# Maxima and exponentials of a score row block in two chunks, of three banks and one bank, instead of three

**Profile.** How to read it: one execution, slowest core, us unless ns; L and a number is a source line. 1 busy time by engine, 2 the same in 40 slices (tenths; PEclk the granted TensorE clock), 3 DMA queues, 4 the chain that set the end, 5 groups by cost and what they waited for, 6 DMA issues and landing times.

```text
span 122.6 us, 1929 instructions
## 1 busy us (share of the span) xinstructions
PE 111.4 (91%) x584; PEld 93.7 (76%) x584; DVE 88.8 (72%) x255; ACT 66.0 (54%) x145; POOL 50.5 (41%) x51
## 2 busy tenths in 40 slices
PE   5959989979999999999999998969998969999990
PEld 5739967939989889899988897848876658888850
DVE  2478967817759949595669993998999958765442
ACT  4354998378197182918593235329955265634400
POOL 2240913099946606230360240283443447466400
DMA  3999799940024000000000000000000000020002
GB/s 90 317 367 282 279 415 407 409 190 16 0 36 165 0 0 0 0 0 0 5 0 0 0 3 0 0 0 5 0 0 0 0 0 5 0 86 0 5 3 86
DMA packets 4067, 9.71 MB, mean 79 GB/s; under 512 B 852, under 2 KB 2520, under 8 KB 4056
## 3 DMA queue, kind: packets, MB, share of 16 engines
q1 hardware_dynamic: 3768, 9.45, 21.2%
q10 hardware_dynamic: 288, 0.13, 0.4%
HBM read 9.06 MB, written 0.52 MB: 78 GB/s over the span
## 4 chain that ended last, share of the span: by engine, by line
PE 55%; DVE 18%; DMA 13%; issue 5%; ACT 4%; POOL 2%; DVEq 1%; ACTq 0%; SPq 0%
PE ps_x L970 15%; DMA cT<-in_ctxT 11%; PE ps_x L954 8%; PE ps_s L900 6%; PE ps_s L902 6%; PE ps_s L901 6%; DMA x_sb<-in_x 2%; PE ps_x L1049 2%; DVE y L690 2%; PE ps_x L1070 2%; POOL rstd L367 2%; PE ps_x L1072 2%; PE ps_x L1069 2%; DVE probs L797 2%; PE ps_x L991 2%
## 5 line engine op out<-in xcount | busy, mean ns | idle before, releaser
L970 PE MATMUL ps_x<-pT,cN 128*128 128x256 f32 (+1 forms) x104 | 26.9, 381 | 0.2
L420 POOL TENSOR_TENSOR z_lo<-probs,z_hi 128x512 fp32r<-128x512 f32 x11 | 14.3, 1297 | 14.3 <-ACT z_hi L519 14.3
L970 PEld LDWEIGHTS ps_x<-pT,cN 128*128 128x128 f32 (+1 forms) x104 | 17.7, 190 | 2.0 <-issue 0.7
L954 PE MATMUL ps_x<-ident,probs 128*128 128x128 f32 (+1 forms) x104 | 16.1, 274 | 0.5 <-ACT probs L456 0.5
L646 DVE TENSOR_REDUCE chunk_max<-ps_s 128x1 f32<-128x800 f32 (+2 forms) x21 | 14.3, 706 | 2.8 <-PE ps_s L902 2.6
L797 DVE TENSOR_TENSOR probs<-probs,ps_s 128x512 f32<-128x512 f32 (+1 forms) x17 | 11.0, 654 | 6.9 <-PE ps_s L902 5.1
L456 ACT ACTIVATE probs<-ps_s,neg_max 128x800 f32<-128x800 f32 (+2 forms) x21 | 14.6, 708 | 2.3 <-DVE neg_max L652 2.2
L367 POOL TENSOR_TENSOR rstd<-vareps,neghalf 128x2 f32<-128x2 f32 (+1 forms) x7 | 6.3, 901 | 22.8 <-DVE vareps L614 22.7
L468 ACT COPY pT<-ps_x 128x512 f32<-128x512 f32 x16 | 9.4, 585 | 11.6 <-PE ps_x L954 11.5
L513 ACT ACTIVATE probs<-ps_s 128x512 f32<-128x512 f32 (+1 forms) x19 | 10.9, 578 | 8.4 <-PE ps_s L902 8.2
L900 PE MATMUL ps_s<-yT_hi,w_hi 128*128 128x512 f32 x36 | 14.8, 412 | 0.5 <-DVE probs L797 0.5
(11 more groups left out here) (128 smaller groups left out, 222.3 us busy)
## 6 DMA issues: line engine op xcount, KB each, us to landing
cN<-in_ctxN SPq DMA_DIRECT2D x4, 768.0 KB
cT<-in_ctxT SPq DMA_DIRECT2D x3, 800.5 KB, 11.4
w_raw<-in_w1T SPq DMA_DIRECT2D x1, 576.0 KB, 11.4
w_raw<-in_w3T SPq DMA_DIRECT2D x1, 576.0 KB, 12.4
w_raw<-in_w2T SPq DMA_DIRECT2D x1, 576.0 KB, 3.7
out_T<-xnT SPq DMA_DIRECT2D x4, 128.0 KB, 1.8
cT<-in_ctxT SPq DMA_DIRECT2D x1, 400.0 KB, 3.7
x_sb<-in_x SPq DMA_DIRECT2D x2, 128.0 KB, 3.3
```

Of the source, the lines that this page charges most:

```text
L420: nc.gpsimd.tensor_tensor(z_lo[:, k, :], z[i % Z_RING], z_hi[:, k, :].bitcast(F32), ALU.subtract).then_inc(s_zlo, 1)
L954: ins = nc.tensor.transpose(ps_t[0:rows(t), g % 2, o:o + P], probs[:, b % 2, qt, t * P:t * P + rows(t)], ident[:, :])
L970: ins = nc.tensor.matmul(ps_o[:, 0:SEQ], cN[0:r, b, t * D:(t + 1) * D], pT[0:r, g % PT_RING, n * SEQ:(n + 1) * SEQ], start=(t == 0), stop= ...
```

**Starting point.**

| | before |
|---|---|
| time, median of 3 runs | 123.57 us (123.25 to 125.37) |
| profiled execution: its time, its span | 124.3 us, 122.6 us |
| PE (TensorE) busy | 111.4 us, 91% |
| DVE (VectorE) busy | 88.8 us, 72% |
| ACT (ScalarE) busy | 66.0 us, 54% |
| POOL (GpSimd) busy | 50.5 us, 41% |
| TensorE busy from 10.0 to 26.5 us | 15.05 of 16.50 us |
| TensorE busy from 26.5 to 58.7 us | 31.93 of 32.20 us |
| TensorE busy from 58.7 to 72.0 us | 13.30 of 13.30 us |
| TensorE busy from 72.0 to 100.0 us | 24.76 of 28.00 us |
| chunk maxima (L646): count, busy, mean | 21 on `ps_s`, 14.3 us, 706 ns |
| exponentials (L456): 800, 400, 401 elements, mean | 932, 591, 599 ns |

**Computes.**

```python
# cross-attention; keys, values from ctx_1024 (4, 1601, 128)
Q = einsum('bsd,ed->bse', layernorm(x), Wq); K = einsum('bsd,ed->bse', ctx, Wk); V = einsum('bsd,ed->bse', ctx, Wv)
x = x + tanh(g_xattn) * einsum('bqk,bkd->bqd', softmax(einsum('bqd,bkd->bqk', Q, K)), V)
# 16 experts (hidden 64) in 4 groups, top 4 by sigmoid scores in the 2 best groups, plus one shared expert
h = layernorm(x)
x = x + tanh(g_ffn) * (sum_e w_e(h) * (silu(h @ w1_e.T) * (h @ w3_e.T)) @ w2_e.T + shared(h))
```

**Patch.** The chunks of a row block are banks 0 to 2 (1200 scores) and bank 3 (401), instead of banks 0 and 1, bank 2, bank 3. Everything that loops over the chunks follows: the first load of `cT`, the casts, the low parts, the signals, the maxima and the exponentials. TensorE's order of products stays as it was, but for `query(1)`, which comes after three banks instead of two; `score(b, qt, 0)` waits for the exponential of all three banks before its first product.

```diff
-CHUNK_BANKS = ((0, 1), (2, 2), (3, 3))
+CHUNK_BANKS = ((0, 2), (3, 3))
...
             cT_high(0, 1)
-            cT_high(0, 2)
             move_x(1)
...
             cT_low0(1)
-            cT_low0(2)
...
                     chunk_maximum(b, qt, 0)
                     if b == 0 and qt == 0:
                         q_low(1)
-                    chunk_maximum(b, qt, 1)
                     for g in before:
                         move_pair(g)
...
                         norm_y(b - 2)
-                    chunk_maximum(b, qt, 2)
+                    chunk_maximum(b, qt, 1)
                     maximum(b, qt)
...
                     score(b, qt, 0)
                     if b == 0 and qt == 0:
                         query(1)
-                    score(b, qt, 1)
                     for g in before:
                         unit(g)
...
                         logits(0)
-                    score(b, qt, 2)
+                    score(b, qt, 1)
                     for n, g in enumerate(after):
                         unit(g)
```

**Predicted.** TensorE, busy almost without a gap from 26.5 to 72 us, was taken as the bound; -0.1 us for casts, +0.3 for the release, about +0.1 for the hold gave 0.3 us slower: 123.85 us, between 122.9 and 125.0.

**Outcome.** The kernel now needs 1.8% more time.

The changed kernel takes 1.0183 of the time of the kernel before (95% interval 1.0152 to 1.0214), about 2.2 us more; the interval does not tell whether that is over or under 2%. Its median is 127.33 us (125.72 to 130.02, 4 runs) against 123.82 us (123.25 to 125.37, 4 runs).

What follows compares the result with a forecast made beforehand.

Steps and rivals of the forecast that it cites:

- the slack: Before the casts of batch 2: ScalarE's 2.31 us wait for the context swallows the first row blocks' delay of some tenths.
- The second step that failed: Starts of row blocks other than the seventh: a little more room, so each should lose under 0.1 us.
- The late release: Seventh row block's start: the third bank lengthens the exponential by 0.34 us, so the scores start 0.3 us later.
- a longer hold of VectorE: Ahead of the seventh row block: tiny VectorE operation held 0.7 us longer by GpSimd's subtraction; likely share about 0.1 us.
- The landing of batch 2: Context load before the casts of batch 2: its landing can shift either way by half a microsecond.
- The 0.1 us that two casts save: Casts of batch 2: two instead of three take perhaps 0.1 us less of 1.72 us, the one gain on the path.

**Why the prediction was wrong.**

**The main cause.** The slowdown comes from the pieces in which the context is loaded, cast and split, which the same constant widened along with the maxima and exponentials, and mostly from those of batch 0: the first load of `cT`, its cast and its low part. With maxima and exponentials in two chunks and every load, cast and low part back in three pieces, the kernel took 1.0029 of the time before (interval 0.9994 to 1.0065); with only batch 0's back, 1.0079 (1.0052 to 1.0105); with the change whole, 1.0183. By difference, about 1.0% goes to the wide pieces of batch 0, 0.5% to those of the later batches, 0.3%, not clear of noise, to the chunks themselves. The split between the batches is less sure than the sum. With two more warm-up products the changed kernel took 1.0248 (1.0182 to 1.0315), and 1.0153 (1.0106 to 1.0199) with the later pieces narrow, which gives the later pieces 1.0%, by intervals that overlap. No run took the load, the cast and the low part of batch 0 apart.

**Where it shows.** The first rows of x land up to 1 us earlier or later from one execution to the next, so starts are counted here from the first statistics of x. "Changed" is the changed kernel with two more warm-up products, in an execution of 125.31 us; the others are the kernel before and two with maxima and exponentials in two chunks, one with the pieces of all batches in three, one with those of batch 0 alone.

| us after the first statistics of x | before | all pieces in three | batch 0 in three | changed |
|---|---|---|---|---|
| first statistics, from the span's start | 3.74 | 3.16 | 3.19 | 3.10 |
| first score | 5.81 | 5.82 | 5.82 | 6.74 |
| fifth row block's scores | 25.95 | 25.90 | 26.01 | 26.91 |
| seventh row block's scores | 40.33 | 40.32 | 40.75 | 41.66 |
| end of the span | 118.86 | 119.24 | 119.71 | 120.30 |

0.93 us is lost ahead of the first score and 0.40 us more by the seventh row block. After it all four take 78.5 to 79.0 us, the kernel before the least. That places 1.4 us; the changed kernel as it stands took 2.2 us more, and no trace was taken of the two executions (125.72 and 125.85 us) behind its ratio, so where the rest lies stays open.

**The step that failed: the slack.** The prediction said that the larger first chunk delays the first row blocks by some tenths, and that the 2.31 us in which ScalarE stood before the casts of batch 2 swallow this. The delay was 0.93 us in the execution of the table: VectorE waited 0.42 us for the second part of x, which is queued behind the larger piece, and GpSimd's reciprocal root took 1.79 instead of 1.38 us beside VectorE's wider low part. In the kernel with batch 0 wide, the later pieces narrow and the longer warm-up, where the second part of x had landed in time, it was 0.49 us. Nothing swallowed it. The slack was ScalarE's, not TensorE's, which had only the 0.91 us that it waited for the query of batch 2, and the chunks themselves used that up. With all pieces narrow the third row block started 0.81 us and the fourth 1.13 us later than before, and the query no longer waited at all. So the whole delay was passed on: the fifth row block came 0.96 us later in the changed kernel, and where the delay was 0.49 us, the fourth came 0.50 us later than with all pieces narrow.

The second step that failed is a term that the prediction put at nearly nothing: row blocks other than the seventh should have had room and lose under 0.1 us each. The third and the fourth had none. In the kernel before they started 0.06 us after the exponential's sum had been read:

```profile
14.25 0.19 ACT L456 ACTIVATION_READ_ACCUMULATOR probs<-ps_s,neg_max 128x1 f32 x1
14.50 0.45 PE L900 MATMUL ps_s<-cT_hi,q_hi 128*128 128x400 f32 x1
...
19.84 0.20 ACT L456 ACTIVATION_READ_ACCUMULATOR probs<-ps_s,neg_max 128x1 f32 x1
20.10 0.45 PE L900 MATMUL ps_s<-cT_hi,q_hi 128*128 128x400 f32 x1
```

With all pieces narrow TensorE waited 0.71 and 0.63 us there for three-bank exponentials. The wider exponential (1.26 for 0.93 us) is 0.33 us of it; the rest is that it also starts later, by 0.48 us at the third row block, since the maximum ahead of it has to wait for three banks.

**The late release.** The prediction put 0.3 us at the start of the seventh row block and 0.1 us for a longer hold of VectorE. The size of the wider exponential was right (0.34 us expected, 0.33 us measured), and so was the sum at this place, but by luck. With maxima and exponentials in two chunks and all pieces narrow the release cost nothing there: the block started at 40.32 us after the first statistics, against 40.33 us, because the maximum before it was also earlier (38.73 against 39.07 us). With only the later pieces wide it started at 40.75 us, 0.42 us late: a VectorE operation of two elements per partition was held 2.18 us, until GpSimd's low part ended, and the block waited 0.27 us. So the loss there came with the wide low part and the hold; the wider release alone made none.

The page "SBUF — State Buffer" of the Trainium skill, section "Who interferes with whom", says that a VectorE instruction in a two-port mode contends with GpSimd, that one with two SBUF inputs contends with a GpSimd instruction that reads SBUF, and that whichever issues first holds the shared ports for its whole instruction. By that rule a wider piece on one engine is a longer hold of the other. The traces agree in both directions (1.44 to 2.18 us on VectorE, 1.38 to 1.79 us on GpSimd); in which mode the VectorE operation ran they do not show.

**The landing of batch 2.** The prediction let it shift by half a microsecond. It did not: 19.77 us after the first statistics before, 19.60 us in the changed kernel. The 0.1 us that two casts save was there (1.62 against 1.72 us), but no longer on the path.

**TensorE's level at the front.** The prediction had no term for it. Whether the two executions behind the ratio of 1.0183 hold any of it is not shown. In the profiled execution of 128.82 us TensorE stood 0.73 us until Wk had landed, and its 400 wide products then started 0.33 us apart, the 1.2 GHz level, until 13.6 us, instead of 0.18 us: 9 times 0.15 us, 1.4 us, on the first row block. In this late front the normalization of the last x rows fell under GpSimd's low part of batch 2, where it took 3.53 instead of 1.12 us. The kernel with narrow later pieces but a wide batch 0 waited 0.79 us for Wk and ran at the same level. With two more warm-up products ahead of Wq Wk both kernels showed the upper level from the first score. But that is one execution of each, and in one of them TensorE still waited 0.31 us for Wk. In the kernel with only batch 0 narrow, which did not wait for Wk, four 128-column matmuls of the warm-up at 6.11 us still took 1.06 us, as in the changed kernel; with all pieces narrow they took 0.61 us. The times with the longer warm-up still spread from 125.3 to 127.0 us and, with narrow later pieces, from 124.9 to 128.5 us. So that the wait for Wk sets the level is not shown.

The page "TensorE: Matmul & The Clock Gate" of the Trainium skill, section "What's actually happening", says that the engine is throttled by default and that activity releases the throttle. The spacing of 0.33 us first and 0.18 us from 13.6 us on, in the execution of 128.82 us, agrees.

**What to carry to other kernels.**

A constant that divides one stage often divides others: list everything that loops over it, and price each on its own, the start of the kernel first: here the wider first load, cast and low part cost more than the chunks that were meant to change. Slack belongs to one engine at one place; before it is spent on a delay, see what else in the same change draws on it. When two engines hold each other up, wider instructions on one are longer waits on the other, however well they are hidden by themselves.

**What the runs showed of the hardware.**

The row of the granted clock read 1.00 from 0 to 26.5 us in the profiled execution of the changed kernel, in which 400 column products started 0.33 us apart up to 13.6 us and 0.18 us apart behind that: the level was to be read from the spacing, not from that row. And an operation of two elements per partition on VectorE, 0.17 us when alone, took 1.15, 1.44 or 2.18 us, always until GpSimd's instruction beside it had ended.
